# Feed-forward sums with the tokens on the partitions of PSUM

## What was changed

Each tile of the sums now stands with its 112 tokens on the partitions and the 256 channels along the row, two tiles to a PSUM bank. The parts of the products are the stationary operand of the scatter, 128 x 112 for each tile, and the selection table is the moving one, 256 columns wide. The dense product is turned in the same way. Each bank is started by an identity product in float32 that puts the residual x2 of two tiles there. Copy, turn and add are gone; statistics and the last scaling read PSUM. The statistics of the first half come four units sooner. The semaphores and the buffer of the removed steps go too (left out below).

```diff
@@ -1626,9 +1626,9 @@
 HIDDEN_AT = {1: [1], 2: [2], 3: [3], 7: [4, 5], 9: [6], 11: [7], 15: [8]}
 POW_AT = 2
 GAP_AT, SHARES_AT = 12, 13
-BACK_AT, COPY_AT, NORMALISE_AT = NST + 5, NST + 2, NST + 7
+NORMALISE_AT = NST + 4
 POOL_UNTIL, POOL_FIRST, POOL_LAST = 8, (NST + 6, NST + 7, NST + 8, NST + 9), (NST + 11, NST + 13)
-SHIFT_AT = NST + 12
+SHIFT_AT = NST + 9
 
 
 def feed_forward_phase(nc, io, keep):
@@ -1679,6 +1675,10 @@
         def store(engine, which):
             out = io["out"].rearrange("b s d -> (b s) d").rearrange("(i p) d -> p i d", p=TT)
             engine.dma_start(out[:, which[0]:which[-1] + 1], y_sb[:, which[0]:which[-1] + 1]).then_inc(stored, 16)
+
+        def summed(i):
+
+            return ps[0:TT, 4 + i // 2, (i % 2) * D:(i % 2 + 1) * D]
 
         def on_pool(n):
 
@@ -1742,12 +1742,14 @@
                     x2T_hi, x2T_lo = x2T_parts(keep, h)
                     if h == 1:
                         pe.wait_ge(late_out, 1 + HIDDEN.index(("T", 1, 0)))
-                    for m in range(KT):
-                        e = slice(m * P, (m + 1) * P)
-                        mm = [t for k in range(KT) for t in ((wT_hi[:, k, e], x2T_hi[:, k]), (wT_hi[:, k, e], x2T_lo[:, k]),
-                                                             (wT_lo[:, k, e], x2T_hi[:, k]))]
-                        for n, (w, x) in enumerate(mm):
-                            nc.tensor.matmul(ps[:, 4 + 2 * h + m, 0:HALF], w, x, start=n == 0, stop=False)
+                    for i in tiles(h)[::2]:
+                        nc.tensor.matmul(ps[0:TT, 4 + i // 2, 0:2 * D], keep["ident"][0:TT, 0:TT],
+                                         x2[:, i:i + 2].rearrange("p i d -> p (i d)"), start=True, stop=False)
+                    for j, i in enumerate(tiles(h)):
+                        t = slice(j * TT, (j + 1) * TT)
+                        for k in range(KT):
+                            for x, w in ((x2T_hi, wT_hi), (x2T_hi, wT_lo), (x2T_lo, wT_hi)):
+                                nc.tensor.matmul(summed(i), x[:, k, t], w[:, k], start=False, stop=False)
 
                 def values(n):
 
@@ -1763,10 +1765,10 @@
 
                     h, j = UNIT[n]
                     wait_lo(pe, n)
-                    for m in range(KT):
+                    for q, i in enumerate(tiles(h)):
                         for part in (prod_hi, prod_lo):
-                            last = nc.tensor.matmul(ps[:, 4 + 2 * h + m, 0:HALF], pick_r[:, j, m * P:(m + 1) * P], part[:, n % BUFS],
-                                                    start=False, stop=j == NST - 1 and part is prod_lo)
+                            last = nc.tensor.matmul(summed(i), part[:, n % BUFS, q * TT:(q + 1) * TT], pick_r[:, j], start=False,
+                                                    stop=j == NST - 1 and part is prod_lo and i % 2 == 1)
                     last.then_inc(contributed, 1)
 
                 def hidden(k):
@@ -1783,16 +1785,6 @@
                         pe.wait_ge(keep["route_steps"], 2 * ROUTE_STEPS)
                     late_unit_on_tensor(nc, keep, u, h, ps[:, k % 2]).then_inc(late_in_psum, 1)
 
-                def back(h):
-
-                    pe.wait_ge(ff_copied, KT * (h + 1))
-                    for j, i in enumerate(tiles(h)):
-                        for m in range(KT):
-                            last = nc.tensor.transpose(ps[0:TT, 4 + 2 * h + j // 2, (j % 2) * D + m * P:(j % 2) * D + (m + 1) * P],
-                                                       ffT[:, m, i * TT:(i + 1) * TT], keep["ident"][:])
-                        if j % 2:
-                            last.then_inc(ff_in_psum, 1)
-
                 hidden(0)
                 values(0)
                 values(1)
@@ -1806,8 +1798,6 @@
                             values(n)
                         if j >= LAG:
                             scatter(n - LAG)
-                        if n == BACK_AT:
-                            back(0)
                         if h == 0 and n > 1:
                             for k in HIDDEN_AT.get(n, []):
                                 hidden(k)
@@ -1815,8 +1805,6 @@
                         dense(1)
                     for n in range((h + 1) * NST - LAG, (h + 1) * NST):
                         scatter(n)
-                back(1)
-
             @block.scalar
             def _(act):
                 def hidden(k):
@@ -1827,15 +1815,10 @@
                     if u == ("T", KT - 1, 0):
                         store_transposed(act, io, keep, 1)
 
-                def copied(h):
-                    act.wait_ge(contributed, (h + 1) * NST)
-                    for m in range(KT):
-                        nc.scalar.activation(ffT[:, m, half_of(h)], ps[:, 4 + 2 * h + m, 0:HALF], ACT.Copy).then_inc(ff_copied, 1)
-
                 def centred(h, which):
                     act.wait_ge(shift_ready, h + 1)
                     for i in which:
-                        nc.scalar.activation(y_sb[:, i], resid3[:, i], ACT.Identity, scale=rstd[:, i:i + 1], bias=shift3[:, i:i + 1]).then_inc(y_ready[2 * h], 1)
+                        nc.scalar.activation(y_sb[:, i], summed(i), ACT.Identity, scale=rstd[:, i:i + 1], bias=shift3[:, i:i + 1]).then_inc(y_ready[2 * h], 1)
 
                 for h in range(2):
                     for j in range(NST):
@@ -1849,26 +1832,17 @@
                                 hidden(k)
                         if n == GAP_AT:
                             gap_on_scalar(nc, act, keep, 1)
-                        if n == COPY_AT:
-                            copied(0)
                 centred(0, tiles(0))
-                copied(1)
                 centred(1, tiles(1)[HT // 2:])
                 act.wait_ge(y_ready[2], HT // 2)
                 store(act, tiles(1)[HT // 2:])
 
             @block.vector
             def _(dve):
-                def add_residual(h):
-                    for j, i in enumerate(tiles(h)):
-                        if j % 2 == 0:
-                            dve.wait_ge(ff_in_psum, 2 * h + j // 2 + 1)
-                        nc.vector.tensor_tensor(resid3[:, i], ps[0:TT, 4 + 2 * h + j // 2, (j % 2) * D:(j % 2 + 1) * D], x2[:, i], ALU.add).then_inc(resid3_ready, 1)
-
                 def statistics(h):
+                    dve.wait_ge(contributed, (h + 1) * NST)
                     for i in tiles(h):
-                        dve.wait_ge(resid3_ready, i + 1)
-                        nc.vector.bn_stats(stats[:, i], resid3[:, i]).then_inc(stats_ready, 1)
+                        nc.vector.bn_stats(stats[:, i], summed(i)).then_inc(stats_ready, 1)
 
                 def variance(h):
                     g = slice(h * HT, (h + 1) * HT)
@@ -1912,19 +1886,16 @@
                             for k in HIDDEN_AT.get(n, []):
                                 late(k)
                         if n == NORMALISE_AT:
-                            add_residual(0)
+                            statistics(0)
                         if n == NORMALISE_AT + 1:
-                            statistics(0)
-                        if n == NORMALISE_AT + 2:
                             variance(0)
                         if n == SHIFT_AT:
                             shifted(0)
-                add_residual(1)
                 statistics(1)
                 variance(1)
                 shifted(1)
                 for i in tiles(1)[:HT // 2]:
-                    nc.vector.tensor_scalar(y_sb[:, i], resid3[:, i], mv[:, i, 0:1], rstd[:, i:i + 1], ALU.subtract, ALU.mult).then_inc(y_ready[1], 1)
+                    nc.vector.tensor_scalar(y_sb[:, i], summed(i), mv[:, i, 0:1], rstd[:, i:i + 1], ALU.subtract, ALU.mult).then_inc(y_ready[1], 1)
 
 
 def build_program(nc, io):
```

More of the change, by code:

```diff
@@ L1647, in feed_forward_phase @@
         prod_hi, prod_lo = (split(stacks[:, k * BUFS * HALF:(k + 1) * BUFS * HALF], BUFS) for k in range(2))
-        ffT = sb("ffT", [P, KT, T])
-        resid3 = y_sb = sb("y_sb", [TT, NT, D])
+        y_sb = sb("y_sb", [TT, NT, D])
         stats = sb("stats3", [TT, NT, 6])
@@ L1664, in feed_forward_phase @@
         contributed = sem("contributed")
-        ff_copied = sem("ff_copied")
-        ff_in_psum = sem("ff_in_psum")
-        resid3_ready = sem("resid3_ready")
         stats_ready = sem("stats3_ready")
```

## The computation

```python
def _L0_ffn_ref(x, gate_w, W, atoms, expert_atom_weights, importance, mask_idx):
    xt = x.reshape(-1, H)                                   # 896 x 256
    logits = jnp.clip(xt @ gate_w.T, -50.0, 50.0)
    top_w, top_idx = jax.lax.top_k(logits, TOP_K)
    rw = jax.nn.softmax(top_w, axis=-1)
    deltas = jax.nn.softmax(expert_atom_weights, axis=-1) @ atoms
    weighted = deltas * jax.nn.sigmoid(importance)          # 8 x 2048
    rows = mask_idx // H
    cols = mask_idx % H
    vals = jnp.einsum('tk,tks->ts', rw, weighted[top_idx])  # 896 x 2048
    xg = xt[:, cols]
    contrib = jax.ops.segment_sum((xg * vals).T, rows, num_segments=H)
    out = xt @ W.T + contrib.T
    return out.reshape(B, S, H)

x = _layernorm(x + _L0_ffn_ref(x, ...), axis=-1)
```

## The kernel as it stood

| what | value |
|---|---|
| time, median of 3 runs | 824.86 us (823.77 to 826.47) |
| the profiled execution: time, span | 822.94 us, 821.2 us |
| granted TensorE clock, mean over the span | 0.949 of full speed |
| TensorE busy | 739.7 us (90%) |
| VectorE busy | 503.3 us (61%) |
| ScalarE busy | 510.3 us (62%) |
| GpSimd busy | 221.4 us (27%) |
| scatters of L1768: 128 multiplies | 33.3 us, mean of one 389 ns |
| GpSimd's low parts (L1718): 14 | 15.9 us, mean of one 1158 ns |
| turns of the sums (L1791), both halves: 16 | 2.1 us |
| residual adds (L1866), both halves: 8 | 2.8 us |

### Profiler output for the unedited kernel

The page is one execution under the profiler, slowest core; times in us unless marked ns, Lnnn a source line. Parts: engine busy times, 40 slices in busy tenths (PEclk is TensorE's granted clock), DMA queues, the critical chain, the costliest instruction groups (busy, mean ns, idle before and its releaser), DMA issues. The chain is left out here.

```text
span 821.2 us, 18344 instructions
## 1 busy us (share of the span) xinstructions
PE 739.7 (90%) x7341; PEld 621.8 (76%) x7341; DVE 503.3 (61%) x988; ACT 510.3 (62%) x854; POOL 221.4 (27%) x177
## 2 busy tenths in 40 slices
PE   6647999999999999999999999999999999647854
PEld 3434878888888888888888888888888887436743
DVE  2985645565655666566656665665566557545655
ACT  4432467685877677677767776777676768332323
POOL 1030224040504050404131321324040500524632
PEclk9956999999999999999999999999999999768978
DMA  9029888887888778878787777788778855720521
GB/s 262 13 92 250 204 201 177 203 183 185 170 204 178 187 166 206 184 179 182 185 199 163 189 163 189 164 196 178 185 169 202 177 110 118 199 68 1 144 60 45
DMA packets 60036, 134.09 MB, mean 163 GB/s; under 512 B 25192, under 2 KB 43224, under 8 KB 59864
## 3 DMA queue, kind: packets, MB, share of 16 engines
q1 hardware_dynamic: 55632, 124.31, 64.7%
q0 software_dynamic: 2048, 7.34, 3.3%
q10 hardware_dynamic: 2272, 1.27, 0.5%
HBM read 53.39 MB, written 5.57 MB: 72 GB/s over the span
## 5 line engine op out<-in xcount | busy, mean ns | idle before, releaser
L1304 ACT ACTIVATE probsT<-ps_T 125x448 f32<-125x448 f32 x376 | 191.1, 542 | 160.9 <-PE ps_T L1182 144.9
L1401 DVE CUSTOM_DVE_ANT_0 scores<-ps_scores,mask_sb 112x1500 f32<-112x1500 f32 x128 | 219.8, 1717 | 94.3 <-PE ps_scores L1158 88.5
L1182 PE MATMUL ps_T<-ident,scores 112*128 112x112 f32 (+1 forms) x1536 | 196.4, 264 | 19.4 <-ACT probsT L1304 17.1
L1182 PEld LDWEIGHTS ps_T<-ident,scores 112*128 112x128 f32 (+1 forms) x1536 | 170.2, 146 | 54.6 <-ACT probsT L1304 36.7
L1292 ACT ACTIVATE scores<-scores,shift 112x1500 f32<-112x1500 f32 x128 | 197.1, 1542 | 6.3 <-DVE shift L1401 5.7
L1146 PE MATMUL ps_proj<-wkvT,room 128*125 128x256 f32 x1152 | 162.7, 291 | 0.2 <-POOL room L1078 0.2
L1139 PE MATMUL ps_proj<-room,wkvT 128*128 128x500 f32 x576 | 148.4, 403 | 10.1 <-DVE room L1488 9.3
L1076 POOL CAST room<-ctx_rows 128x1000 fp32r<-128x1000 f32 x45 | 45.9, 1020 | 409.6 <-PE ps_proj L1139 390.0
L1146 PEld LDWEIGHTS ps_proj<-wkvT,room 128*125 128x125 f32 x1152 | 144.4, 189 | 10.0 <-issue 8.7
L1139 PEld LDWEIGHTS ps_proj<-room,wkvT 128*128 128x128 f32 x576 | 105.4, 192 | 29.0 <-issue 9.7
L1158 PE MATMUL ps_scores<-k_stack,q_stack 96*112 96x500 f32 x384 | 118.2, 415 | 2.8 <-issue 1.5
(11 more groups left out here) (247 smaller groups left out, 479.8 us busy)
## 6 DMA issues: line engine op xcount, KB each, us to landing
k_stack<-room SPq DMA_DIRECT2D x384, 187.5 KB, 3.9
ctx_rows<-in_ctx SPq DMA_DIRECT2D x48, 500.0 KB, 5.5
mask_sb<-in_mask_BxSxS_ff SPq DMA_DIRECT2D x32, 328.1 KB
q_stack<-q_hi SPq DMA_DIRECT2D x32, 112.0 KB, 5.3
q_hi<-k_stack SPq DMA_DIRECT2D x4, 448.0 KB, 3.8
q_lo<-k_stack SPq DMA_DIRECT2D x4, 448.0 KB, 4.0
q_stack<-q_lo SPq DMA_DIRECT2D x16, 112.0 KB, 5.4
xT<-in_xT SPq DMA_DIRECT2D x2, 448.0 KB, 6.2
```

The costliest lines, as they stand in the source:

```text
L1182: last = nc.tensor.transpose(ps_T[0:wide, (TB * t + k) % 2, j * PN:(j + 1) * PN], scores[:, t % 2, key:key + wide], keep["ident"][0:PN, 0:PN])
L1304: nc.scalar.activation(probsT[:, t % 2, k * TC:(k + 1) * TC], ps_T[0:LT, (TB * t + k) % 2, 0:TC * PN].rearrange("p (j n) -> p j n", j=TC), ...
L1401: nc.vector.tensor_tensor_reduce(out=split(scores[:, t % 2], NC), in0=ps_scores[0:PN, :, 0:LC], in1=split(mask_sb[:, a], NC), scale=-1.0, ...
```

## Forecast, written ahead of the run

TensorE and a chain of waits were taken to bound the kernel, one after the other. Gathers later +2.5, wider scatters +1.9, shorter end -3.0 summed to +1.4 us, giving 826.3 us, range 822.3 to 829.5.

## Timing with the edit

Run time went up by 0.55%.

| what | before | changed |
|---|---|---|
| time, median of 26 runs | 823.95 us | 828.33 us |
| ratio, with 95% interval | 1 | 1.0055 (1.0039 to 1.0072) |
| the profiled execution: time, span | 822.94 us, 821.2 us | 829.07 us, 827.0 us |
| granted TensorE clock over the span | 0.949 | 0.952 |
| scatter multiplies | 128 in 33.3 us | 256 in 38.8 us |

A forecast was written before the change was run, and what follows sets the result against it.

The forecast's parts named there:

- The start of the second half: Last attention tile's turn, x2, store, gathers and first second-half product form one chain; lengthening the first dense block moves the rest.
- The longer dense block: First half, ahead of the gathers: two identity products, a slow clock and wider scatters put the gathers 2.5 us later.
- The price of the two identity products: First dense block: two new full-precision identity products of 512 columns cost about 1.9 us.
- 24 dense multiplies take as long as the twelve did: Dense block: 24 multiplies of 256 columns take about 3.3 us, as long as twelve of 448.
- The wider scatters: Second half: eight multiplies a unit add 3.2 us, less half the turns and 0.3 us of covered waits: +1.9 us.
- busy in all of ten microseconds: Second half: TensorE busy 10.00 of 10 us from 790 to 800, so the added scatter time counts.
- The shorter end: Tail: copies, turns and residual add go; statistics can begin 0.1 us behind the last multiply: -3.0 us.
- within 0.3%: Outcome for the kernel's time: changed by no more than 0.3% either way, chance 0.50.
- slower by over 0.3%: Outcome for the kernel's time: longer by more than 0.3%, chance 0.35.
- The strongest way to the other side: VectorE, not TensorE, paces the second half; wider scatter hides, dropped adds shorten it by 1.4 us: 823.0 us.
- the dropped adds: Second half: VectorE drops half of its 2.8 us of adds, 1.4 us shorter if VectorE sets the pace.

## Review

### Why the time fell into the predicted range and the account was wrong

**The main cause.** The changed kernel is 0.55% slower (interval 0.39 to 0.72%) chiefly because the first product of the second half comes 8.02 us behind the issue of the last gather, instead of 3.98: 4.04 us. While the gathers of the second half move their data, TensorE's signals reach the other engines late, and once some 73 to 85 multiplies have gone out since the first gather, the multiplies themselves come late too (the hold-up); the kernel before has only 64 to issue. With the gathers left out of the changed kernel, the gaps were gone and it took 816.81 us. With the kernel before's scatter and dense multiplies split in two, the first product came 7.92 us behind the last gather, in the old layout, and the kernel took 827.10 us. With the high parts of seven units of the first half left out, and so half of their scatter multiplies, the new layout came down to 4.58 us, and the kernel to 825.92 us (ratio to before 1.0018, interval 0.9989 to 1.0048, which overlaps the change's own). What in the chip holds TensorE up was not settled. The Trainium skill, in "Runtime: NRT & Kernel Launch", section "Instruction fetch mechanics", says that instructions are fetched in 16 KiB blocks by DMA and that this is mostly hidden; the trace does not speak for it as the cause, since the changed kernel has two such fetches (0.02 and 0.01 MB) between 771 and 773 us, 8 us ahead of the first gap, and none in the 10 us of the gaps. It is not ruled out: the kernel before has its 0.02 MB fetch only behind the gathers, between 789 and 792 us.

**The start of the second half.** The prediction strung the turn of the last attention tile, its store, gathers and the first product of the second half into one chain, with VectorE's 11.86 us of idle time at its end, so that a longer first dense block only moves that product. This is the step that failed: it put TensorE's work beside the gathers at nothing. In both kernels TensorE is held up until the gathers end. In the kernel before it had issued all its work by then, the first two gathers had landed at 769.23 us, and the signal of the values came at 787.83 us. The changed one had 19 scatter multiplies left, which took 4.21 us at a granted clock of 0.53; at full clock, with the gathers left out, 24 of them took 2.99 us. Nothing in the sum stood for that.

**The longer dense block: +2.5 us up to the gathers.** The two profiled executions showed +0.73 us up to the first gather and +0.50 us to the last. But the first trace of the kernel before had a granted clock of 0.78 to 0.80 where a second had 1.00. The mean of both, 20.33 and 17.77 us, is 19.05 us from the first product of the first half to the first gather, beside 21.06 us in the changed kernel: 2.0 us, from traces that differ by 2.6 us themselves. The price of the two identity products, 1.9 us, was right: they took 1.88 us. That 24 dense multiplies take as long as the twelve did, 3.3 us, held only against the twelve at the lower clock: at full clock the twelve took 2.68 us in the second trace, and the 24 took 3.39 us.

**The wider scatters: +1.9 us in the second half.** Mis-sized. From the first product of the second half to its last scatter the changed kernel took 23.34 us, the two traces of the kernel before 22.19 and 23.10 us: 0.7 us more than their mean. And that is another wait: VectorE stood 3.56 us for the reciprocal deviations from GpSimd, because the shift had been put three units sooner. With that put back alone this stretch took 21.90 us, less than either trace of before, so eight multiplies a unit cost there no more than the turns that went gave back. That run took 827.74 us (ratio to before 1.0022, interval 0.9996 to 1.0049). A unit took TensorE 1.15 us instead of 1.02, but only where TensorE set the pace; that it was busy in all of ten microseconds did not mean that it did so in all of the 22.

**The shorter end: -3.0 us.** Right. Statistics began 0.03 us behind the last scatter instead of 3.08 us, and the whole tail was 3.46 us shorter.

**The sum.** It was +2.5 + 1.9 - 3.0 = +1.4 us, 826.3 us; measured were 828.33 us and about +4.5 us. From the first product of the first half to the end, the trace of the changed kernel has 79.71 us and those of the kernel before 76.75 and 75.03 us, so +3.8 us over their mean: 2.0 to the first gather, 0.5 to the last, 4.0 for the hold-up, 0.7 for the second half and -3.5 at the end. That the time still fell into the range was luck in part: the 1.9 us for the second half, of which 0.7 us came, stood in for part of the missing 4 us, and the sum started from 824.86 us, 0.9 us above the later median of before. The 50% went to "within 0.3%"; the case that came true, slower by over 0.3%, had 35%. The strongest way to the other side, a second half paced by VectorE, was half true: the wide scatters did hide there, but the dropped adds did not make it 1.4 us shorter, as the 21.90 us beside 22.19 us show.

### What to carry to other kernels

When a change doubles the number of TensorE instructions at the same column count, look at what runs beside them: under indirect gathers it was the count and not the busy time (85 multiplies in 12.3 us of TensorE's time against 64 in 13.2 us) that went with a dependent engine's start 11 us behind its matmul instead of 2. A wait on a gather that looks like pure data latency may hide a held-up engine, so compare the start of the waiting instruction with that of the matmul it needs. And read a stage's cost from more than one execution of the kernel before, since a lower clock in one trace was worth 1 us here.

### What the runs showed of the hardware

TensorE's records and its signals can part. In the kernel before, the first values of the second half are recorded at 779.04 us, and the increments of their semaphore at 787.83 and 787.86 us, when the gathers have ended; VectorE, with nothing else to do and its gathered rows there since 769.23 us, starts at 787.91 us. With the gathers left out of the changed kernel, the increments follow within 0.02 us of the multiplies' ends. The Trainium skill, in "Perfetto Trace Analysis", section "Summary: the profiler window per engine type", says that for TensorE the profiler reports an estimated end and leaves the semaphore's way out; the trace agrees, as the gap shows in no record of the multiply but at the semaphore and at the engine that waits. Whether the recording of the profile itself has a part in the hold-up was not tried.

A 112x512 identity product in float32 took 0.94 us at full clock (two in 1.88 us), and eight scatter multiplies of 256 columns behind 112-column weights took 1.10 us, beside 0.98 us for four of 448 columns.
